# Identity products on TensorE between the stages of a two-layer convolution and attention kernel: with and without

## The diff under test

All calls of `keep_busy` and the function itself are taken out, with the semaphore waits that only paced them. Everything else stands. The diff, cut to its core:

```diff
-        def keep_busy(bank, n, first=0):
-
-            for _ in range(n):
-                nc.tensor.matmul(banks[:, bank, first:first + P], identity, identity, start=True, stop=True)
...
                 pe.wait_ge(consts_loaded, 16)
-                pe.wait_ge(st_used, C - 1)
-                keep_busy(7, 6)
-                pe.wait_ge(st_used, C)
-                keep_busy(7, 8)
                 for step in tensor:
                     step(pe)
-                    keep_busy(7, 4)
-                keep_busy(7, 4)
...
                 for d in (4, 5):
                     n = (C - 1) * KT + d
-                    for k in range(LATE):
-                        if d == 4:
-                            pe.wait_ge(early_taps, min((n + 1) * EARLY + max(k - 1, 0), C * KT * EARLY))
-                            keep_busy(*((7, 2, HALF - P) if d == 4 else (2, 2)))
-                        pe.wait_ge(late_taps, n * LATE + k + 1)
-                        keep_busy(*((7, 2, HALF - P) if d == 4 else (2, 2)))
                     for i in range(len(PIECES)):
                         turn(C - 1, d, i)
...
-            SOFTMAX_PACE = [*range(3, 3 + 4 * (2 * ROUNDS + 5), 4), 52, 53, 57, 61]
...
-                for n in SOFTMAX_PACE:
-                    pe.wait_ge(t_chain, n)
-                    keep_busy(2, 2)
-                pe.wait_ge(t_mixed, 1)
-                keep_busy(2, 4)
...
-                keep_busy(4, 3)
                 pe.wait_ge(x1_ready, C * T)
-                keep_busy(4, 4)
                 pe.wait_ge(counted, C * T)
-                keep_busy(4, 2)
                 for step in tensor:
                     step(pe)
-                    keep_busy(4, 5)
```

## What the kernel has to compute

```python
qkv = _dwconv3x3(jnp.einsum('bchw,oc->bohw', _gn(x), w_qkv), w_dw)
q, k, v = jnp.split(qkv, 3, axis=1)              # 8 heads of 48 channels
attn = jnp.einsum('bhcn,bhdn->bhcd', l2norm(q), l2norm(k)) * temperature
for kk, a in zip([24, 32, 36, 38], [a1, a2, a3, a4]):
    out = out + a * jnp.einsum('bhcd,bhdn->bhcn', _topk_softmax(attn, kk), v)
x = x + jnp.einsum('bchw,oc->bohw', out, w_proj)

t = jnp.einsum('bchw,oc->bohw', _gn(x), w_in)
t = irfft2(rfft2(blocks_8x8(t)) * fft_filter)
t = depthwise_conv3x3(t, w_dw)
x = x + jnp.einsum('bchw,oc->bohw', gelu(t[:, :half]) * t[:, half:], w_out)
```

## Baseline

| | before |
|---|---|
| time, median of 3 runs | 1481.39 us (1480.4 to 1482.77) |
| profiled execution, its own time | 1472.07 us |
| its span on core 1, the slowest | 1470.3 us |
| spans of the 8 cores | 1459.8 to 1470.3 us |
| busy TensorE / VectorE / ScalarE / GpSimd | 86% / 87% / 76% / 74% |
| mean granted TensorE clock, core 1 | 0.940 |
| `L228` identity matmuls, core 1 | 214, from 87.2 to 1261.2 us |

### Profiler output for the unedited kernel

One profiled execution on the slowest core, in us unless ns is written; L12 is line 12 of the kernel. 1 busy time (PEld: TensorE's weight loads), 2 busy tenths in 40 slices (PEclk: granted clock), 3 DMA queues, 4 the chain that ended last, 5 costly groups with the idle time before them and its releaser, 6 DMA issues. The chain is left out here.

```text
span 1470.3 us, 21149 instructions; the slowest of 8 cores (1459.8 to 1470.3 us)
## 1 busy us (share of the span) xinstructions
PE 1263.1 (86%) x7549; PEld 1002.5 (68%) x7549; DVE 1285.4 (87%) x1335; ACT 1115.7 (76%) x1688; POOL 1081.4 (74%) x574
## 2 busy tenths in 40 slices
PE   0059999999998999988998998977899999998996
PEld 0047777777776777776776776766688888897773
DVE  4767999999999999999999999997998995217998
ACT  1026989989999998899999899995466566458873
POOL 2004898989998899898998998877476676237873
PEclk9998988989999998999999999988888888999998
DMA  9953656566666656656656657366687772000012
GB/s 294 333 185 77 155 139 183 152 150 183 172 144 184 169 137 185 175 133 180 176 133 183 175 130 193 89 165 177 220 268 235 229 252 88 1 1 1 38 43 92
DMA packets 107644, 228.60 MB, mean 155 GB/s; under 512 B 6340, under 2 KB 59156, under 8 KB 107412
## 3 DMA queue, kind: packets, MB, share of 16 engines
q1 hardware_dynamic: 87028, 152.75, 32.4%
q0 software_dynamic: 19824, 73.93, 22.7%
q10 hardware_dynamic: 688, 0.58, 0.1%
HBM read 129.58 MB, written 31.59 MB: 110 GB/s over the span
## 5 line engine op out<-in xcount | busy, mean ns | idle before, releaser
L942 DVE SCALAR_TENSOR_TENSOR banks<-arena,taps,banks 128x1024 f32<-128x1024 f32 x609 | 751.5, 1284 | 31.5 <-ACT banks L710 21.3
L868 POOL TENSOR_TENSOR pool_y<-pool_y,product 128x1024 f32<-128x1024 f32 x159 | 397.2, 2503 | 10.3 <-POOL y L877 3.8
L586 PE MATMUL banks<-x_high,wq_high 128*128 128x512 f32 x864 | 367.0, 425 | 9.3 <-ACT arena L692 9.3
L586 PE MATMUL banks<-x_low,wq_high 128*128 128x512 f32 x864 | 348.9, 404 | 0.0
L586 PE MATMUL banks<-x_high,wq_low 128*128 128x512 f32 x864 | 348.7, 404 | 0.0
L710 ACT ACTIVATE product<-arena,taps 128x1024 f32<-128x1024 f32 x222 | 257.4, 1188 | 2.1 <-POOL y L877 1.9
L692 ACT ACTIVATE arena<-banks,bias 128x512 f32<-128x512 f32 (+1 forms) x256 | 183.0, 715 | 42.0 <-PE banks L586 18.9
L586 PEld LDWEIGHTS banks<-x_high,wq_high 128*128 128x128 f32 x864 | 168.4, 195 | 45.2 <-ACT arena L692 13.8
L586 PEld LDWEIGHTS banks<-x_low,wq_high 128*128 128x128 f32 x864 | 167.6, 194 | 40.4
L586 PEld LDWEIGHTS banks<-x_high,wq_low 128*128 128x128 f32 x864 | 168.7, 195 | 30.5
L597 PE MATMUL banks<-consts,y 128*128 128x128 f32 x768 | 125.1, 287 | 59.8 <-ACT qkT L751 54.7
(11 more groups left out here) (172 smaller groups left out, 2192.4 us busy)
## 6 DMA issues: line engine op xcount, KB each, us to landing
pool_y<-sent POOLq DMA_DIRECT2D x96, 512.0 KB, 4.6
a_x<-in_x SPq DMA_DIRECT2D x16, 1536.0 KB, 10.6
x<-in_x SPq DMA_DIRECT2D x16, 1536.0 KB, 11.0
x_high<-in_x POOLq DMA_DIRECT2D x15, 1536.0 KB, 11.9
v_scratch<-pool_y SPq DMA_DIRECT2D x32, 512.0 KB, 3.4
arena<-v_scratch SPq DMA_DIRECT2D x16, 1024.0 KB, 7.5
arena<-in_x SPq DMA_DIRECT2D x9, 1536.0 KB, 25.1
arena<-arena SPq DMA_DIRECT2D x88, 128.0 KB, 3.7
```

The source lines that it names most:

```text
L586: last = nc.tensor.matmul(up[h], w[:, k, columns(t)], xp[:, c % 2, k, h * HALF:(h + 1) * HALF], start=(k == 0 and i == 0), stop=(k == T - ...
L868: nc.gpsimd.tensor_tensor(pool_y[:, e], pool_y[:, e], product[:, n % PRODUCTS], ALU.add).then_inc(pooled, 1)
L942: nc.vector.scalar_tensor_tensor(image(to), shifted(t, tap), taps[:, t, tap:tap + 1], image(acc[d % 2]), ALU.mult, ALU.add).then_inc(done, 1)
```

## On the chip

About level: a run takes 0.19% more time than it did.

| | before | after |
|---|---|---|
| median of 20 executions | 1480.38 us | 1483.26 us |
| ratio, 95% interval | | 1.0019 [1.0012, 1.0026] |
| profiled execution, its own time | 1472.07 us | 1483.37 us |
| span of the slowest core | 1470.3 us (core 1) | 1481.5 us (core 5) |
| busy TensorE / VectorE / ScalarE / GpSimd | 86% / 87% / 76% / 74% | 87% / 87% / 75% / 73% |

The kernel became slower by 0.19%, some 2.8 us. The two profiled executions differ by 11 us, four times as much, so a plain comparison of these two traces would mislead; it took a second trace of each kernel to split that difference. In some executions of either kernel the cores of one die ran some 25 us longer than the others; the medians count every execution, the ratios and their intervals leave those out.

The account below looks back on a forecast made before the run. The prediction took short chains at four seams, where the whole core waits, to bound the kernel. Its terms, 0.7 + 2 + 1.2 + 1 - 0.8, about +4 us, gave 1485.5 us, range 1481.0 to 1490.5 us.

Parts of the forecast that it names:

- four seams: Places where the whole core waits for a short chain; slower TensorE work there was to reach the end, about +4 us.
- shorter queue: First norm: its averaging product would no longer wait about 0.8 us behind queued identity products, a saving of 0.8 us.
- First chunk: TensorE's slow stretch would begin about 1.2 us earlier, from 101.2 us: +0.5 to 2 us, 0.7 in the sum.
- Late taps: Last 48 Gram matmuls at half clock, 2.3 us instead of 1.28, and small products behind about 1 us more: +2 us.
- Mixing products: Twelve products taking 5.80 us: half clock holding to their end grows the last two thirds by up to 2.3: +1.2 us.
- Start of the second layer: Five more matmuls at the slow pace and perhaps a later clock rise, TensorE alone being the chain: +1 us.
- The queue of identity products that holds up two transposes of the late taps: Late taps: removing 6.09 us of identity products gains nothing visible, as ScalarE's square root waits for VectorE.
- The strongest rival named ahead: At the seams the clock is low either way, only the shorter queue counts: the kernel ends at about 1480 us.

## Looking back

### Why the prediction was right, and where its terms were off

The forecast was 1485.5 us, about 4 us above the 1481.39 us then known for the kernel before, from slower first work at four seams against a shorter queue. The kernel went from 1480.38 to 1483.26 us, ratio 1.0019 [1.0012, 1.0026]; on a second occasion the ratio was 1.0026 [1.0015, 1.0037].

The main cause of the loss is TensorE's clock at the seams. Without identity products the granted clock (on core 1) stands at 0.50 (1.2 GHz) in the last products of the late taps, through softmax into the first mixing products, and again in the second norm; before, it stood at 1.00 in the last late taps and the second norm and at 0.89 late in softmax. The first real products behind each pause run at half pace: the 18 one-column bias products of the second norm took 3.97 us instead of 2.14 us. As means of two traces of each kernel, the four seams lengthened by 0.54 us (first norm), 1.06 us (late taps), 0.90 us (mixing set-up) and 1.87 us (second norm), 4.4 us in all. For each seam, putting its own identity products back, and no others, brought it back to its length before, within 0.2 us. For the second norm that is clear on every core; for the first norm it is one execution whose cores differ by more than the gain.

- First chunk, forecast at 0.5 to 2 us and summed at 0.7 us, less 0.8 us for the shorter queue. The first part fits: the first projections took 9.45 us to the first tap instead of 8.76 us. The saving was half as large as forecast: the wait for the norm's averaging product fell from 3.30 to 2.90 us, as only some cores had waited the full 0.8 us. And the slower averaging products lengthened the norm chain between the two, which was no term of the sum. So the seam grew by 0.54 us where the forecast had it 0.1 us shorter.
- Late taps, forecast at 2 us. TensorE slowed by more than that: its last 48 Gram products and the small ones behind them took 6.30 us instead of 3.67 us, as means of the cores. The term was oversized all the same, as the seam grew by 1.06 us: before the change SyncE's wait for the last store of v ended the block, and it hid 1.5 us. The step that failed is that a slower chain was carried to the end without asking what else the block's end waited for.
- Mixing products, forecast at 1.2 us. They slowed by 2 us (4.6 to 6.6 us as means; the forecast had read a core with 5.80 us, and five of the eight took 4.11 us) and the seam grew by 0.90 us. With these products fast, TensorE waits for a load and, on most cores, for GpSimd's first split; that swallowed the rest.
- Start of the second layer, forecast at 1 us in its first matmuls. This step was wrong in its place. The second layer took the same 165.3 us before and after, in two traces of each. The slow pace at its start ends 3.0 to 6.2 us behind its first product with or without identity products; with those of the second norm put back alone, it ended 5.9 us behind it on one core. The loss sits just ahead: the bias products took 3.97 us instead of 2.14 us (2.33 us as the mean of two traces, as 4 of their 16 cores took 2.4 to 3.2 us), and the norm chain with its two averaging products some 0.25 us more, so that the second norm grew by 1.87 us, the largest of the four. The sum had no term for it: the second norm's products of one column had been left out.
- The queue of identity products that holds up two transposes of the late taps for 6.09 us, forecast to cost nothing, as ScalarE waits for VectorE there. Consistent with the traces: with the identity products of this seam put back alone it took 10.42 us, against 11.5 us without them, so the queue did no net harm.

That the forecast sum of 4.1 us lies so near the 4.4 us of the seams is partly luck. The late taps, the mixing products and the second layer were forecast 2.2 us too high together, and the two norms 2.5 us too low.

The strongest rival named ahead, that the clock is low either way and only the queue counts (1480 us), was wrong: it held for the start of the second layer, and for the first part of the projections and of the mixing products.

A rival that arose from the first two traces, that the long mixing stage (223.5 against 229.3 us) had slowed by the change, fell: the kernel before, traced again, took 227.65 us there and the changed kernel 228.26 us, and with the identity products of the softmax put back straight ahead of it, it took 228.55 us.

What stays open is the difference between the 4.4 us of the seams and the 2.8 us of the first comparison, whose interval ends at 3.8 us; the second comparison gives 3.8 us with an interval from 2.2 to 5.5 us and holds it. The seams are means over the cores, the time is that of the slowest core, and the long stages vary by more than this difference from one execution to the next. No seam's gain by itself was shown in total time, only in the traces.

### What to carry to other kernels

Work that nobody reads can pay where an engine waits on a chain and its clock falls: look in the trace for the granted clock behind each pause, and for what runs there on the chain, even products of one column. Size the gain by the seam and not by the products: here, at two of the four seams, more than half of what the products lost was hidden, behind a store, a load and another engine's split. Price the small products on the chain too: 18 products of one column were the largest part. And where two traces differ mostly in a long dense stage far from the edit, trace both kernels once more before explaining it.

### What the runs showed of the hardware

- The granted clock of a dense stage varied between executions of like code: 0.82 to 0.90 over 1040 to 1240 us on the cores of the two traces of before, and 0.95 to 1.00 on all eight cores of the two runs that had only the late taps' or only the first norm's identity products, where the long stage took 212.9 and 213.5 us instead of 223 to 229 us. The Trainium skill, "TensorE: Matmul & The Clock Gate", section "Seeing it yourself", describes a peak-current limiter at 13/16 (0.81) of the clock for a die on which three or more cores run dense matmuls, held while the load lasts. The stretches at 0.82 to 0.84 are near it; those at 0.95 to 1.00, with all eight cores in the same dense stage, do not fit it.
- The same variation hardly touched the stage with the taps: with the clock at 0.98 or 0.86 on core 4 of the same kernel, TensorE was busy 741 or 796 us of 830, and the stage took 882.7 or 883.3 us, as VectorE (814 us busy) sets its pace.
- The clock column can't be trusted at the start of TensorE's work. The changed kernel, core 5, the stretch of the first projections, and then its timeline there:

```profile
102.00:110.00 8.00, 7.71 (x30) 6.61 (x31) 4.38 (x10) 4.67 (x11) 0.05 (x1) 1.00 0.92 220
```

```profile
104.36 0.63 PE L575 MATMUL banks<-x_high,wq_high 128*128 128x512 f32 x1
104.79 0.63 PE L575 MATMUL banks<-x_high,wq_low 128*128 128x512 f32 x1
...
107.65 0.39 PE L575 MATMUL banks<-x_high,wq_high 128*128 128x512 f32 x1
107.88 0.39 PE L575 MATMUL banks<-x_high,wq_low 128*128 128x512 f32 x1
```

The column reads 1.00, and the matmuls start 0.43 us apart at first and 0.23 us apart later: the pace tells the clock where the column does not. In the kernel before, matmuls of this form start 0.42 to 0.43 us apart as well from 102 to 104 us, and there the column reads 0.59.
